# Seven-product feed-forward chunks: weights split in two parts, rounded on ScalarE, token sums read from PSUM, five down-weight slots

## The diff under test

The rounding of mixed weights and of down weights moves from VectorE to ScalarE. The seven weight parts are stored in another order and released in two groups: five parts (`mixed_lo`) for the chunk's first product, the other two (`piece_lo`) for its sixth product here and the one that is left for later; a chunk's rounding waits for the product p35 of chunk c - 2 instead of p167. `mix` gets two buffers, down weights five slots. Two token sums are made by GpSimd ahead of the layer; the other token half is read straight from the transposed tiles in PSUM. Two of the four token low parts move from VectorE to GpSimd. The building of the attention masks moves behind the first layer's start.

```diff
+WD_SLOTS = 5
             if phase == 0:
                 return 4 + t % 4
-            return t % 2 if phase == 2 and t < TILES // 2 else 6 + t % 2
+            if phase == 1:
+                return 6 + t % 2
+            return t % 2 if t < QT else (6, 7, 4, 5)[t - QT]
...
 # GpSimd
+            def token_sum(f, k):
+                pool.wait_ge(xt_ready, 2 * TILES * f + QT)
+                if f == 1 and k == 0:
+                    pool.wait_ge(gate_done, CU + 1)
+                at = (slice(None), slice(2 * k, 2 * k + 2), slice(0, 512))
+                nc.gpsimd.tensor_tensor(sums_of[f][k][:, :, :], xt_his[f][at].bitcast(F32), xt_los[f][at].bitcast(F32),
+                                        ALU.add).then_inc(tokens_summed, 1)
+            def token_low(f, i):
...
             def mixed_low(f, c):
                 pool.wait_ge(mixed_hi, mixed_no(f, c) + 1)
-                nc.gpsimd.tensor_tensor(lo[:, 0:2], raw_w[:, 1:3], hi[:, 0:2].bitcast(F32), ALU.subtract)
-                nc.gpsimd.tensor_tensor(lo[:, 3:7], mixes[f][:, :], hi[:, 3:7].bitcast(F32),
+                nc.gpsimd.tensor_tensor(lo[:, 0:2], mixed_raw(f, c)[:, 1:3], hi[:, 0:2].bitcast(F32), ALU.subtract)
+                nc.gpsimd.tensor_tensor(lo[:, 2:5], mixes[f][c % 2][:, 0:3], hi[:, 2:5].bitcast(F32),
                                         ALU.subtract).then_inc(mixed_lo, 1)
             def last_low(f, c):
                 pool.wait_ge(piece_hi, piece_no["gu", f, c] + 1)
-                nc.gpsimd.tensor_tensor(gu_los[f][c % 2][:, 2], raw_w[:, 3], gu_his[f][c % 2][:, 2].bitcast(F32),
+                nc.gpsimd.tensor_tensor(lo[:, 5], mixes[f][c % 2][:, 3], hi[:, 5].bitcast(F32), ALU.subtract)
+                nc.gpsimd.tensor_tensor(lo[:, 6], mixed_raw(f, c)[:, 3], hi[:, 6].bitcast(F32),
                                         ALU.subtract).then_inc(piece_lo, 1)
             def ffn(f, first):
+                mixed_low(f, 2)
+                last_low(f, 2)
                 for u in range(first, CU):
                     low(f, *UNIT_ORDER[u])
                     if u == 1:
-                        mixed_low(f, 2)
-                        last_low(f, 2)
+                        token_low(f, 0)
+                        token_low(f, 1)
...
                     if c > CLASSIC:
                         low(f, c - 1, 1)
-                        low(f, c - 1, 0)
                     if 4 <= c + 1 < NCH:
                         last_low(f, c + 1)
+                    if c > CLASSIC:
+                        low(f, c - 1, 0)
...
 # ScalarE
+            def mixed_high(f, c):
+                hi = gu_his[f][c % 2]
+                act.wait_ge(mix_ready, mixed_no(f, c) + 1)
...
+                elif c >= 4:
+                    act.wait_ge(p35_done, mixed_no(f, c - 2) + 1)
+                nc.scalar.activation(hi[:, 0:2], mixed_raw(f, c)[:, 1:3], ACT.Copy)
+                nc.scalar.activation(hi[:, 2:5], mixes[f][c % 2][:, 0:3], ACT.Copy).then_inc(mixed_hi, 1)
+            def last_high(f, c):
...
+            def down_high(f, c):
+                if c >= WD_SLOTS:
+                    act.wait_ge(down_done, FFN_UPDATES * f + TILES * (phase_of(c - WD_SLOTS) + 1))
+                split_high(("wd", f, c))
             def ffn(f, first):
...
+                mixed_high(f, 2)
+                last_high(f, 2)
+                silu(f, 1)
...
                     keep(f, c, 0, 0, p1_done, gate0_ready, p1_kept)
                     keep(f, c, 1, 2, p5_done, up1_ready, p5_kept)
                     if c > CLASSIC:
                         high(f, c - 1, 1)
+                    if 4 <= c + 1 < NCH:
+                        last_high(f, c + 1)
+                    if c + 1 < NCH:
+                        down_high(f, c + 1)
                     keep(f, c, 2, 0, p16_done, gate1_ready, p16_kept)
                     if c > CLASSIC:
                         high(f, c - 1, 0)
                     mixed_silu(f, c, 0, gate0_ready, silu0_done)
+                    if c + 2 < NCH:
+                        mixed_high(f, c + 2)
                     mixed_silu(f, c, 1, gate1_ready, silu1_done)
...
 # VectorE
+            def token_mix(f, i):
+                step = 4 * f + i
+                if i in (0, 3):
+                    dve.wait_ge(tokens_summed, 2 * f + 1 + i // 3)
+                for t in (4, 6):
+                    bank = turn_bank(2 * f, t)
+                    turned = ps[:, bank:bank + 2, :].rearrange("p t (k n) -> p t k n", k=KC)
...
+                    x, y = ((first, here(s[0])), (second, d[0]), (d[1], here(s[0])), (here(s[1]), d[1]))[i]
+                    last = nc.vector.tensor_tensor(d[i], x, y, ALU.subtract)
             def ffn(f, first):
...
+                if f == 1:
+                    mix_weights(f, 2)
+                token_mix(f, 0)
+                token_mix(f, 1)
+                gated(f, 1)
+                token_mix(f, 2)
+                token_mix(f, 3)
+                gated(f, 2)
+                token_low(f, 2)
+                token_low(f, 3)
+                mix_weights(f, 3)
+                gated(f, 3)
                 for c in range(CLASSIC, NCH):
                     if c > CLASSIC:
                         mixed_gated(f, c - 1)
-                    if 4 <= c + 1 < NCH:
-                        last_high(f, c + 1)
+                    if c + 2 < NCH:
+                        mix_weights(f, c + 2)
                     gate_sum(f, c, 0, 0, p2_done, p1_kept, gate0_ready)
...
-                    if c + 1 < NCH:
-                        split_high(("wd", f, c + 1))
-                    if c + 2 < NCH:
-                        mix_weights(f, c + 2)
-                        mixed_high(f, c + 2)
...
 # TensorE
             def mixed(f, c):
-                pe.wait_ge(piece_lo, piece_no["gu", f, c] + 1)
+                pe.wait_ge(mixed_lo, g + 1)
...
-                part(f, c, 2, 3, mixed_half(f, 0), True).then_inc(p5_done, 1)
+                part(f, c, 2, 2, mixed_half(f, 0), True).then_inc(p5_done, 1)
...
                 pe.wait_ge(p16_kept, g + 1)
+                pe.wait_ge(piece_lo, piece_no["gu", f, c] + 1)
                 part(f, c, 0, 5, mixed_half(f, 2), False).then_inc(p167_done, 1)
```

More of the change, by code:

```diff
@@ L243, in build @@
         mcols = at(y_base, "mcols", [P, 2, P], F32R)
-        upper = at(138112, "upper", [P, P], BF16)
+        upper = at(146304, "upper", [P, P], BF16)
         xt_hi = at(212928, "xt_hi", [P, KC, B * S], F32R)
@@ L254, in build @@
         act_lo = at(72576, "act_lo", [P, SLOTS, B * S], F32R)
[L255 to L260, removed]
+        wd_hi = [at(88960 + 2048 * n, f"wd_hi{n}", [P, D], F32R) for n in range(WD_SLOTS)]
+        wd_lo = [at(99200 + 2048 * n, f"wd_lo{n}", [P, D], F32R) for n in range(WD_SLOTS)]
+        t_hi = at(109440, "t_hi", [P, 4, 2, 512], F32R)
+        t_lo = at(125824, "t_lo", [P, 4, 2, 512], F32R)
+        t_f = at(125824, "t_f", [P, 4, 2, 512], F32)
+        sums = [at(offset, f"sum{n}", [P, 2, 512], F32) for n, offset in enumerate((68480, 84864))]
         cg_hi = at(147392, "cg_hi", [P, CLASSIC, 4, 2, P], F32R)
@@ L267, in build @@
         kept = at(186304, "kept", [P, 3, 512], F32)
-        mix = at(192448, "mix", [P, 4, 2, P], F32)
+        mix = [at(offset, f"mix{n}", [P, 4, 2, P], F32) for n, offset in enumerate((192448, 142208))]
         memory = [(xt_hi, xt_lo, wd_hi, wd_lo, act_hi, act_lo, t_hi, t_lo, t_f, sums, cg_hi, cg_lo, gu_hi, gu_lo, silu_g,
@@ L288, in build @@
         act_lo2 = at(196544, "act_lo2", [P, SLOTS, B * S], F32R)
-        wd_hi2 = at(78720, "wd_hi2", [P, SLOTS, D], F32R)
-        wd_lo2 = at(56192, "wd_lo2", [P, SLOTS, D], F32R)
+        wd_hi2 = [at(78720 + 2048 * n, f"wd_hi2{n}", [P, D], F32R) for n in range(WD_SLOTS)]
+        wd_lo2 = [at(161728 if n == SLOTS else 56192 + 2048 * n, f"wd_lo2{n}", [P, D], F32R) for n in range(WD_SLOTS)]
         t_hi2 = at(163776, "t_hi2", [P, 4, 2, 512], F32R)
@@ L293, in build @@
         t_f2 = at(180160, "t_f2", [P, 4, 2, 512], F32)
-        sums2 = [at(offset, f"sum2{n}", [P, 2, 512], F32) for n, offset in enumerate((212928, 225216, 196544, 208832))]
+        sums2 = [at(offset, f"sum2{n}", [P, 2, 512], F32) for n, offset in enumerate((212928, 225216))]
         cg_hi2 = at(147392, "cg_hi2", [P, CLASSIC, 4, 2, P], F32R)
@@ L301, in build @@
         kept2 = at(129920, "kept2", [P, 3, 512], F32)
-        mix2 = at(136064, "mix2", [P, 4, 2, P], F32)
+        mix2 = [at(offset, f"mix2{n}", [P, 4, 2, P], F32) for n, offset in enumerate((136064, 140160))]
         memory += [(xt_hi2, xt_lo2, wd_hi2, wd_lo2, act_hi2, act_lo2, t_hi2, t_lo2, t_f2, sums2, cg_hi2, cg_lo2, gu_hi2,
@@ L345, in build @@
         t_ready = sem("t_ready")
+        tokens_summed = sem("tokens_summed")
+        t_ready2 = sem("t_ready2")
+        mix_ready = sem("mix_ready")
         mixed_hi = sem("mixed_hi")
@@ L441, in piece_source, with mixed_raw @@
             return {"qk": w_qkv[c], "v": w_qkv[4 + c % 2], "wo": w_out[c % 2]}[kind], PIECE
```

(104 more changed lines are left out.)

## The computation

```python
x = x + 0.5 * ffn(layernorm(x))     # the ffn below begins with its own RMS norm, weight ln_w
x = x + attention(layernorm(x))     # causal, ALiBi, clipped qkv, norm of q and k
x = x + 0.5 * ffn(layernorm(x))

def ffn(x):
    nx = x * rsqrt(mean(x * x) + 1e-5) * ln_w
    g, u = nx @ gate_w.T, nx @ up_w.T          # 512 -> 1792
    return (silu(g) * u) @ down_w.T            # 1792 -> 512
```

## Baseline

| | us |
|---|---|
| median of 3 runs | 793.76 (792.32 to 795.68) |
| the profiled execution, its own time | 794.59 |
| its span in the profile | 792.7 |
| TensorE busy (share of span) | 709.5 (89%) |
| VectorE busy | 520.9 (66%) |
| GpSimd busy | 336.3 (42%) |
| ScalarE busy | 275.1 (35%) |
| mean granted TensorE clock | 0.963 |

### Its profile

How to read it: one execution, slowest core, us unless ns; L and a number is a source line. 1 busy time by engine, 2 the same in 40 slices (tenths; PEclk the granted TensorE clock), 3 DMA queues, 4 the chain that set the end, 5 groups by cost and what they waited for, 6 DMA issues and landing times.

```text
span 792.7 us, 11157 instructions
## 1 busy us (share of the span) xinstructions
PE 709.5 (89%) x4202; PEld 529.6 (67%) x4202; DVE 520.9 (66%) x795; ACT 275.1 (35%) x440; POOL 336.3 (42%) x292
## 2 busy tenths in 40 slices
PE   3948989989899689998998999999489899898998
PEld 2836867768678468875555555567368678676786
DVE  6698375573753777648788876738983755737634
ACT  4432032230322115652666654663321321212311
POOL 4577075371752656640022010103571662636711
PEclk9979999999999799999999999999889999999999
DMA  6102011020220131584556350000020210202002
GB/s 245 28 27 80 13 67 53 28 80 13 67 67 26 56 121 39 167 172 134 143 145 133 84 122 3 23 21 14 26 80 14 67 53 27 76 17 67 13 1 107
DMA packets 19604, 53.94 MB, mean 68 GB/s; under 512 B 2944, under 2 KB 3456, under 8 KB 17920
## 3 DMA queue, kind: packets, MB, share of 16 engines
q1 hardware_dynamic: 19552, 53.23, 23.3%
HBM read 42.48 MB, written 11.14 MB: 68 GB/s over the span
## 4 chain that ended last, share of the span: by engine, by line
PE 65%; POOL 15%; DVE 12%; ACT 3%; issue 3%; DMA 1%; SPq 0%; POOLq 0%; DVEq 0%; ACTq 0%
PE ps L1310 17%; PE ps L1311 16%; PE ps L1312 16%; POOL gu_lo L648 5%; POOL act_lo L638 5%; PE ps L1613 4%; POOL gu_lo L647 3%; PE ps L1563 2%; ACT probs L854 2%; PE ps L1539 2%; DVE row_max L1217 2%; PE ps L1549 1%; DVE t_lo L1055 1%; PE ps L1626 1%; PE ps L1650 1%
## 5 line engine op out<-in xcount | busy, mean ns | idle before, releaser
L1007 DVE SCALAR_TENSOR_TENSOR x<-ps,x 128x512 f32<-128x512 f32 x88 | 60.7, 690 | 105.6 <-PE ps L1312 97.1
L783 ACT ACTIVATE kept<-ps 128x512 f32<-128x512 f32 x72 | 42.9, 596 | 243.9 <-PE ps L1312 243.9
L615 POOL TENSOR_TENSOR wd_lo<-raw,wd_hi 128x512 fp32r<-128x512 f32 x28 | 41.8, 1493 | 148.0 <-DVE wd_hi L978 142.0
L1310 PE MATMUL ps<-xt_hi,gu_hi 128*128 128x512 f32 x144 | 60.7, 422 | 45.4 <-POOL gu_lo L655 23.3
L854 ACT ACTIVATE probs<-ps 128x1024 f32<-128x1024 f32 x80 | 80.4, 1024 | 58.3 <-PE ps L1549 58.3
L638 POOL TENSOR_TENSOR act_lo<-act_f,act_hi 128x512 fp32r<-128x512 f32 x56 | 76.4, 1379 | 52.6 <-ACT act_hi L769 52.6
L1217 DVE TENSOR_REDUCE row_max<-ps 128x2 f32<-128x768 f32 (+1 forms) x96 | 79.0, 864 | 22.4 <-PE ps L1563 22.1
L1310 PE MATMUL ps<-wd_hi,act_hi 128*128 128x512 f32 x224 | 90.1, 402 | 1.6 <-POOL act_lo L638 1.3
L1312 PE MATMUL ps<-wd_lo,act_hi 128*128 128x512 f32 x224 | 88.9, 397 | 0.0
L1311 PE MATMUL ps<-wd_hi,act_lo 128*128 128x512 f32 x224 | 88.8, 396 | 0.0
L1310 PE MATMUL ps<-t_hi,gu_hi 128*128 128x512 f32 x192 | 78.5, 409 | 0.2
(11 more groups left out here) (137 smaller groups left out, 1494.7 us busy)
## 6 DMA issues: line engine op xcount, KB each, us to landing
raw<-w_gu SPq DMA_DIRECT2D x28, 512.0 KB, 3.3
stacks<-staged SPq DMA_DIRECT2D x32, 256.0 KB
ring<-stacks SPq DMA_DIRECT2D x32, 256.0 KB
raw<-w_down SPq DMA_DIRECT2D x28, 256.0 KB, 2.6
ring<-stacks SPq DMA_DIRECT2D x32, 128.0 KB
raw<-w_qkv SPq DMA_DIRECT2D x6, 512.0 KB, 3.2
x<-x_in SPq DMA_DIRECT2D x8, 256.0 KB, 7.3
out<-x SPq DMA_DIRECT2D x8, 256.0 KB, 2.1
```

The costliest lines, as they stand in the source:

```text
L615: nc.gpsimd.tensor_tensor(lo, v, hi.bitcast(F32), ALU.subtract).then_inc(piece_lo, 1)
L783: nc.scalar.activation(kepts[f][:, n, :], ps[:, MIX_BANKS[g % 2][bank], :], ACT.Copy).then_inc(kept_now, 1)
L1007: nc.vector.scalar_tensor_tensor(out=x[:, t, :], in0=ps[:, bank, :], scalar=scale, in1=x[:, t, :], op0=ALU.mult, op1=ALU.add).then_inc(x_u ...
L1310: nc.tensor.matmul(dst, w[0], v[0], start=first, stop=False, skip_group_check=parts)
```

## Measured

The kernel now needs 4.8% less time.

The changed kernel took 755.64 us (752.3 to 757.5, 4 runs) against 793.04 us before (also 4 runs): ratio 0.9518, 95% interval 0.9472 to 0.9564, so 37.4 us less. The profiled execution took 752.3 us, with a span of 750.4 us at a mean granted clock of 0.982 (before 0.963).

The account below looks back on a forecast made before the run. TensorE's stalls in the two feed-forward layers, 45.4 us, were what the change could take. Gains of 21 (weight waits), 12 (layer starts) and 3 (clock) made 36 us, from 793.8 to 758 us; 8 times in 10 between 747 and 774.

Parts of the forecast that it names:

- the sum: The forecast gain over both feed-forward layers: 21 + 12 + 3 = 36 us, from 793.8 to 758 us.
- The ordinary stalls: TensorE's ten waits, 23.3 us, for the last low part of a chunk's weights; about 21 us would go.
- the GpSimd series of 7.4 us: Six low parts, two activation tiles, then the seventh low part on GpSimd; would no longer end at the chunk's start.
- The layers' start: At both feed-forward layers' starts, TensorE's two stalls for a gated tile, 22.1 us together; 12 us would go.
- the estimate that 4 to 6 us of each 11 us stall would be left: At each layer's start the fourth gated tile waits behind chunk 2's low parts on GpSimd, leaving 4 to 6 us.
- The clock: Shorter TensorE stalls give back granted clock (0.94 after ordinary stalls, 0.56 in the long one): perhaps 3 us.
- The other side: ScalarE's five added roundings delay copies TensorE awaits: 2.9 us in each of 20 chunks, 58 us, 816 us; called unlikely.

## Afterwards

### Why the sum was right and its reasons were not

Forecast were 36 us of gain, 758 us; the gain was 37.4 us, 755.6 us. The ordinary stalls did end, but by another path than the one named, and two terms of the sum were off by some 10 us in opposite directions.

**The main cause of the gain is that the rounding of weights moved from VectorE to ScalarE.** With the rounding from chunk 4 on put back on VectorE, the kernel took 797.5 us where it stood, with the sums of the weights, behind the x updates (which add a down phase's products to x) and 792.7 us where it stood ahead of them, against 755.6 us with it on ScalarE and about 794 us before. Three chunks and their down phase, from the first product after one down phase to the first after the next, took (us; busy PE, PEld, DVE, ACT, POOL; clock, DMA share, GB/s) before, with the early rounding on VectorE, and after the change:

```profile
147.62:197.19 49.57, 46.07 (x199) 36.99 (x198) 29.53 (x47) 12.52 (x21) 26.29 (x18) 1.00 0.15 48
143.07:194.50 51.43, 46.64 (x200) 36.85 (x199) 38.77 (x50) 11.97 (x21) 28.06 (x21) 1.00 0.15 46
134.49:180.00 45.51, 45.51 (x199) 37.15 (x198) 27.36 (x35) 19.46 (x36) 28.07 (x21) 1.00 0.18 53
```

After the change TensorE is busy throughout. VectorE's total was under TensorE's 45.5 us in all three, so it was not short of time over the whole turn. With the early rounding it was within the chunks, busy for 11.93 of 12.44 us in one of them, with operations that took longer (a rounding up to 1.95 us in place of 0.28) while GpSimd was at work for 9.48 us; in the order of the kernel before, a chunk with the same rounding on it kept it busy for 7.85 of 10.97 us. The work per turn is nearly the same in these two (50 and 47 instructions). What is shown is that the gain is lost in both orders that were tried on VectorE, not that no order on VectorE would keep it. Both lost 37 us or more, while the chunks gave 28.1 us of the profiled gain: the rest of the changed kernel is arranged for rounding on ScalarE, so these runs don't measure the move's own share.

**The ordinary stalls (forecast: 21 of 23.3 us gone, by an earlier start of the rounding and a first product that waits for five parts only).** All 23.3 us went, but not for the reasons named. With the rounding left on ScalarE, and with one release of all seven parts and the later start of the rounding put back together, the kernel took 755.5 us, the same. The step that failed read the GpSimd series of 7.4 us in the chain as the limit and looked for slack inside it. What made the series late stood one step further back, in VectorE's queue: eight x updates of a down phase, and the sums behind them (98.29 to 100.94 us in the trace before), stood ahead of the rounding. On ScalarE the rounding doesn't stand behind them. Putting it ahead of the x updates on VectorE didn't help either (792.7 us): TensorE then waited 15.2 us for up sums and 9.4 us for x updates, as VectorE ran late.

**The layers' start (forecast: 12 of the 22.1 us wait for the gated tile gone).** That wait fell by 2.1 us only, from 22.1 to 20.0. The failed step is the estimate that 4 to 6 us of each 11 us stall would be left, with the gated tile behind low parts on GpSimd. In fact VectorE lost all four of its token sums in each layer, and not two, and was still the engine that ended last. In the first layer the chain after the change runs through it up to the end of the stall at 53.12 us (start, duration, what):

```profile
41.24 0.69 DVE act_f L1093
41.93 4.83 DVE t_lo L1124 x2
46.76 2.49 DVE mix L1134
...
49.27 1.38 DVE mix L1135
...
52.38 0.61 DVE act_f L1093
53.12 0.76 PE ps L1349
```

The two token low parts that stayed on VectorE take 4.83 us together, beside two on GpSimd that take 6.63 us at the same time, and the sums of chunk 3's weights stand ahead of the gated tile. The start nonetheless brought 11.9 us, by when the first down product of each layer starts in the two traces. That this is the forecast's 12 is chance: 6.1 us of it are the stalls ahead of chunk 3 (3.32 and 2.74 us), which the forecast had among the ordinary ones, and in the first layer chunk 3 then took 9.7 us up to the first down product, 11.4 before, with slow matmuls in it (every 0.42 us) that are gone. With the old start alone put back the kernel took 772.6 us, 17.0 us more than the changed one; 7.0 of these come from two waits that this edit added.

**The clock (forecast: 3 us back).** The mechanism was right, the term too small. TensorE's busy time fell by 16.0 us for the same matmuls. With idle time in the kernel before filled by matmuls of no use, and the instructions that feed TensorE left as they were, the kernel took 787.1 us, 7.1 us less: that much is shown as the cost of the lower clock behind the filled stalls. The rest of the 16.0 us is not taken apart; in part it is the profiled execution, which was the fastest of its four.

**The other side (five roundings per chunk, 2.9 us together, land on TensorE through ScalarE: 816 us).** It didn't come. ScalarE was busy for 6.42 of a chunk's 9.63 us, and none of TensorE's waits in the changed kernel names the copies that it reads.

The waits that went (23.3 + 2.1 us) and the busy time (16.0 us) make 41.4 of the 42.3 us between the two profiled spans. Against the forecast the ordinary stalls gave 2.3 us more, the start's wait 9.9 less and the busy time 13.0 more than the clock's term. So the sum of 36 us came close to the 37.4 us between the medians in good part by luck: two errors of opposite sign nearly cancelled. What stays open: the move to ScalarE alone in the kernel before, rounding on ScalarE behind the x updates, other orders on VectorE, and the five down-weight slots and the two `mix` buffers alone weren't tried, and it isn't known why with late rounding on VectorE the single release was 7 us faster than the split one.

### What to carry to other kernels

When a chain ends in a series on one engine, ask what the first link waited for. Add up the busy time of every engine, over one chunk and over a whole turn of the loop, and do it again for the new order: here the same rounding on VectorE made 29.5 us of busy time per turn in one order and 38.8 us in another, beside GpSimd. Moving work to an engine with room (ScalarE, busy 12.5 of 49.6 us before) ended both troubles here. An idle stretch of TensorE can cost more than its length; count the slow matmuls behind it. Releasing a buffer in parts gained nothing here, since the last part wasn't what TensorE waited for once the rounding was early.

### What the runs showed of the hardware

VectorE's and GpSimd's operations took longer beside each other. With the rounding put back early on VectorE, one of 128x256 took 0.28 us at the least and 1.93 us in the median at one place in the loop, with GpSimd at work for 9.48 of 12.44 us. Two 128x1024 subtractions on VectorE took 4.83 us beside GpSimd's after the change; one took 1.23 us with GpSimd idle (at 42.51 us in the trace before). On GpSimd such a subtraction took 2.45 us in a chunk (103.72 us before) and 3.33 us at the layer's start (49.23 us), where VectorE was full. The same rounding on ScalarE stayed within 0.40 to 0.42 us. The Trainium skill, "GPSIMD Engine Reference", section 1 "Specifications", says that GpSimd's SBUF interfaces are shared with VectorE, with contention for some kinds of VectorE instructions; the durations here agree.

A stall of 2.53 us in the kernel before was followed by matmuls that start every 0.42 us in place of 0.23, about the two clock levels of 1.2 and 2.4 GHz; the granted clock over 105 to 115 us was 0.83. With ten matmuls in the stall it stayed at 1.00. The Trainium skill, "TensorE: Matmul & The Clock Gate", Part 1, describes the low level as the default that activity releases, with which this agrees. Not every such stall costs it: of six stalls of 2.53 to 2.62 us in the trace before, four were followed by such slow matmuls, and the two that ended at 160.05 and 627.45 us left the next ten microseconds at full clock.
